# The layer norm's scaling moved from VectorE to GpSimd in a fused two-layer transformer kernel

## The edit

`make_y` moves from VectorE's program to GpSimd's, where each of its eight calls stands right behind the power that it needs, and is taken out of VectorE's order. `take_shift`, which overwrites x on VectorE, gains a wait for the y of its stage. The operations and their operands stay as they were.

```diff
             def inverse_stds(stage, n, w):
...
+            def make_y(stage, n):
+                pool.wait_ge(rstd_ready, STAT_NO[stage, n, "y"] + 1)
+                for t in range(TT):
+                    ins = pool.tensor_scalar(y[:, n, t, :], x[:, n, t, :], mean_var["y"][:, n, t, 0:1], rstd["y"][:, n, t:t + 1],
+                                             ALU.subtract, ALU.mult)
+                ins.then_inc(y_ready, 1)
...
             inverse_stds(0, 0, "y")
+            make_y(0, 0)
             w_lo(5)
...
             norm_probs(6)
             inverse_stds(0, 1, "y")
+            make_y(0, 1)
             w_lo(9)
             norm_probs(7)
...
             inverse_stds(1, 0, "y")
+            make_y(1, 0)
             norm_probs(24)
...
             inverse_stds(2, 1, "y")
+            make_y(2, 1)
             lin_fold(0, 0)
...
             inverse_stds(3, 0, "y")
+            make_y(3, 0)
             lin_fold(1, 0)
...
@@ VectorE
-            def make_y(stage, n):
-                dve.wait_ge(rstd_ready, STAT_NO[stage, n, "y"] + 1)
-                for t in range(TT):
-                    ins = dve.tensor_scalar(y[:, n, t, :], x[:, n, t, :], mean_var["y"][:, n, t, 0:1], rstd["y"][:, n, t:t + 1],
-                                            ALU.subtract, ALU.mult)
-                ins.then_inc(y_ready, 1)
...
             def take_shift(n):
                 own.after("shift", 3, n)
                 x_ready(3, n)
+                dve.wait_ge(y_ready, Y_NO[3, n] + 1)
...
             w_lo(1)
-            make_y(0, 0)
             yT_lo(0, 0)
...
             shift_sum(2, 1)
-            make_y(2, 1)
             lin_attend(0, 0, 1)
             yT_lo(2, 1)
...
             shift_sum(3, 0)
-            make_y(3, 0)
             lin_attend(1, 0, 1)
             lin_attend(1, 1, 0)
             yT_lo(3, 0)
```

More of the change, by code:

```diff
@@ L1479, in _ @@
             inverse_stds(1, 1, "y")
+            make_y(1, 1)
             h_lo(5)
@@ L1485, in _ @@
             inverse_stds(2, 0, "y")
+            make_y(2, 0)
             h_lo(13)
@@ L1500, in _ @@
             inverse_stds(3, 1, "y")
+            make_y(3, 1)
             prod(20)
@@ L2036, in _ @@
             own_gates()
-            make_y(0, 1)
             inverse_sums(7)
@@ L2121, in _ @@
             maxima(26)
-            make_y(1, 0)
             inverse_sums(25)
@@ L2187, in _ @@
             prod(6)
-            make_y(1, 1)
             h_lo(4)
@@ L2238, in _ @@
             weigh(15)
-            make_y(2, 0)
             prod(16)
@@ L2329, in _ @@
             route1_sides(0)
-            make_y(3, 1)
             route1_above(0)
```

## The program it belongs to

```python
def _layernorm(x, axis=-1, eps=1e-05):
    m = jnp.mean(x, axis=axis, keepdims=True)
    v = jnp.var(x, axis=axis, keepdims=True)
    return (x - m) / jnp.sqrt(v + eps)

x = L0_attn_x                                   # (16, 256, 128)
x = x + _layernorm(_L0_attn_ref(_layernorm(x), ...))
x = x + _layernorm(_L0_ffn_ref(_layernorm(x), ...))
x = x + _layernorm(_L1_attn_ref(_layernorm(x), ...))
x = x + _layernorm(_L1_ffn_ref(_layernorm(x), ...))
```

## Where the time went without the edit

| | before |
|---|---|
| time, median of 3 runs (lowest to highest) | 187.62 us (187.38 to 187.81) |
| the profiled execution: its time, its span on the slowest core | 187.01 us, 185.1 us |
| TensorE matmuls busy | 167.7 us (91%), x1286 |
| VectorE busy | 161.8 us (87%), x498 |
| ScalarE busy | 123.5 us (67%), x319 |
| GpSimd busy | 100.7 us (54%), x134 |

### Profiler output for the unedited kernel

The page is one execution under the profiler, slowest core; times in us unless marked ns, Lnnn a source line. Parts: engine busy times, 40 slices in busy tenths (PEclk is TensorE's granted clock), DMA queues, the critical chain, the costliest instruction groups (busy, mean ns, idle before and its releaser), DMA issues. The chain is left out here.

```text
span 185.1 us, 4032 instructions; the slowest of 8 cores (184.1 to 185.1 us)
## 1 busy us (share of the span) xinstructions
PE 167.7 (91%) x1286; PEld 140.2 (76%) x1286; DVE 161.8 (87%) x498; ACT 123.5 (67%) x319; POOL 100.7 (54%) x134
## 2 busy tenths in 40 slices
PE   7779999999999999999999999997787996889880
PEld 6457787778798788888899999995362495878760
DVE  1379989997989999999999999998898879789995
ACT  3077999997999999984743545670140488998630
POOL 1107976865398687959454007404526626645741
PEclk9999999999999999999999999999997899999996
DMA  4796810003740004400000000000000000000001
GB/s 94 135 300 223 260 55 2 4 2 95 263 127 30 4 0 131 129 0 4 0 0 2 4 2 0 4 0 0 0 0 2 4 0 0 4 0 0 4 0 57
DMA packets 4164, 8.96 MB, mean 48 GB/s; under 512 B 432, under 2 KB 2096, under 8 KB 4144
## 3 DMA queue, kind: packets, MB, share of 16 engines
q1 hardware_dynamic: 3856, 8.58, 16.1%
q10 hardware_dynamic: 288, 0.13, 0.3%
HBM read 8.45 MB, written 0.26 MB: 47 GB/s over the span
## 5 line engine op out<-in xcount | busy, mean ns | idle before, releaser
L1385 POOL TENSOR_SCALAR probs<-probs,inv_sum 128x256 f32<-128x256 f32 x58 | 29.7, 527 | 11.3 <-DVE inv_sum L1646 11.2
L175 PE MATMUL bank<-yT_hi,up_hi 128*128 128x256 f32 x108 | 31.8, 295 | 1.7 <-ACT silu L1065 1.7
L1027 ACT ACTIVATE probs<-bank,neg_max 128x256 f32<-128x256 f32 x64 | 30.0, 492 | 2.0 <-DVE neg_max L1641 1.8
L180 PE MATMUL bank<-yT_lo,up_hi 128*128 128x256 f32 x108 | 30.3, 281 | 0.0
L180 PE MATMUL bank<-yT_hi,up_lo 128*128 128x256 f32 x108 | 30.2, 280 | 0.0
L175 PEld LDWEIGHTS bank<-yT_hi,up_hi 128*128 128x128 f32 x108 | 20.4, 189 | 2.8 <-ACT silu L1065 1.9
L1641 DVE TENSOR_REDUCE neg_max<-bank 128x2 f32<-128x512 f32 x32 | 21.3, 677 | 1.0 <-PE bank L541 0.9
L180 PEld LDWEIGHTS bank<-yT_lo,up_hi 128*128 128x128 f32 x108 | 20.3, 188 | 0.2 <-DVE yT_lo L1559 0.2
L180 PEld LDWEIGHTS bank<-yT_hi,up_lo 128*128 128x128 f32 x108 | 20.4, 189 | 0.0
L1140 ACT ACTIVATE hw_hi<-h 128x512 fp32r<-128x512 f32 (+1 forms) x24 | 14.6, 614 | 8.0 <-DVE h L1846 6.4
L1359 POOL TENSOR_TENSOR rstd_branch<-var_eps,const 128x2 f32<-128x2 f32 x8 | 6.7, 838 | 24.1 <-DVE var_eps L1543 24.1
(11 more groups left out here) (224 smaller groups left out, 513.7 us busy)
## 6 DMA issues: line engine op xcount, KB each, us to landing
raw<-in_w SPq DMA_DIRECT2D x9, 576.0 KB, 4.5
raw<-in_w_qkv SPq DMA_DIRECT2D x4, 256.0 KB, 8.1
raw<-in_w_out SPq DMA_DIRECT2D x1, 512.0 KB, 7.2
small<-in_small SPq DMA_DIRECT2D x1, 431.0 KB, 7.8
raw<-in_w_qkv SPq DMA_DIRECT2D x2, 192.0 KB, 8.4
const<-in_const SPq DMA_DIRECT2D x1, 269.0 KB, 7.7
x<-in_x SPq DMA_DIRECT2D x2, 128.0 KB, 5.8
out<-x SPq DMA_DIRECT2D x4, 64.0 KB, 1.6
```

The lines of the kernel that those rows point to most:

```text
L175: pe.matmul(out, wh, xh, start=start, stop=False)
L180: ins = pe.matmul(out, lhs, rhs, start=False, stop=(stop and i == 1))
L1027: ins = act.activation(probs[:, u % 4, q * N:(q + 1) * N], at("score", u)[:, q * N:(q + 1) * N], ACT.Exp, bias=neg_max[:, u % 4, q:q + 1], ...
L1385: ins = pool.tensor_scalar(v, v, inv_sum[:, u % 4, q:q + 1], 1.0, ALU.mult, ALU.mult)
```

## On the chip

Change in run time: +4.7%.

| | before | after |
|---|---|---|
| time, median of four executions | 187.72 us | 196.63 us |
| the four executions | 187.38, 187.62, 187.81, 202.68 us | 196.13, 196.34, 196.92, 199.07 us |
| ratio to before, 95% interval | | 1.0474 (1.0429 to 1.0519) |
| the profiled execution: time, span of the slowest core | 187.01, 185.1 us | 196.92, 195.0 us |
| spans of the eight cores | 184.1 to 185.1 us | 190.8 to 195.0 us |

In some executions, of the kernel before too, some cores were granted a clock near 0.84 and took some 13 to 18 us longer: medians count these executions, ratios leave them out, and cores are compared at a clock of 0.95 or more.

A forecast was written before the change was run, and what follows sets the result against it. TensorE was taken to set its own pace between 60 and 90 us, VectorE much of it in the linear attention. The terms -1.0 + 3 x 0.2 = -0.4 us gave 187.2 us, range 186.3 to 188.1 us.

The forecast's parts named there:

- a pair of about 0.8 us: roughly 0.2 us longer than on VectorE: All eight pairs on GpSimd: 0.35 to 0.45 us per 128x128 instruction estimated, against 0.60 us a pair on VectorE.
- Five pairs lie where TensorE is saturated or the pair is done early; what they free on VectorE buys little.: Pairs outside the start and the linear attention's 132.22 and 144.81 us: not counted in the sum.
- The relief of VectorE, counted at 1.0 us on the path: Linear attention: VectorE freed of 0.6 us at one pair, about 1.1 us at another; 1.0 of 1.7 us reaches the end.
- the transposes' delay: At the start and at two linear attention pairs, the longer pair makes TensorE's work 0.2 us later each, 3 x 0.2 us.
- The strongest way to the other side: VectorE's relief never on the path, three 0.2 us transpose delays, scalings queued on GpSimd: about 188.2 us; slower given 0.31.

## Looking back

### Why the prediction was wrong

The kernel was forecast at 187.2 us and took 196.6 (187.7 before). The main cause is the form of the moved instruction on GpSimd: subtracting a scalar of each partition and multiplying by another takes 0.79 us for 128x128, so a pair takes 1.58 us where VectorE took 0.60. With a form that only multiplies (the mean is not subtracted), 0.37 us each, in the same eight places, the kernel took 190.3 us: 6.4 of the 8.9 us lost were gone. That is a pair of the length forecast, and still 3 us above the forecast, so the price of the pair was not the only step that failed.

- **The step that failed first: "a pair of about 0.8 us: roughly 0.2 us longer than on VectorE."** It was read from GpSimd's scaling of the probabilities, a multiplication by one scalar and a constant at 527 ns for 128x256. That row does price its own form: multiplying alone, the 128x128 pair took 0.72 us. It does not price a subtraction: subtract with a constant second operand took 720 ns for one instruction. So each of the eight pairs was off by some 0.8 us. The Trainium skill's "GPSIMD Engine Reference", section "4.1 Engine selection", has one-input elementwise work on GpSimd at roughly line rate. The multiplying form agrees (372 ns beside VectorE's 342 ns for 128x128); the subtracting ones, 720 and 794 ns at this one size, do not, and the measurement decides.
- **The step that failed next: "Five pairs lie where TensorE is saturated or the pair is done early; what they free on VectorE buys little."** It looked at what VectorE gains and left out what stands behind the pair on GpSimd. The costliest of all, the pair of stage 1 and stream 0, is among these five: on a core with nearly its full clock the time from its power to the next one ahead of y grew from 30.67 to 33.42 us. With this single pair put back on VectorE the kernel took 193.05 us and the stretch 30.71 us. There y is only 0.2 us later behind its power; it is the scaling of the probabilities, queued behind the pair, for which TensorE waits 1.18 us, and the dense TensorE hands that delay to everything. With the eight pairs made on GpSimd only as extra work, y still coming from VectorE, the kernel already took 194.4 us.
- **A second effect in the same stretch was not foreseen at all.** The delay turned the order in which VectorE and GpSimd start their weight splits (each subtracts a weight's high part from the weight), and VectorE's took 2.11 us instead of 0.64. With VectorE's split moved one place ahead it took 0.66 us again, and the stretch lost 1.1 us. The Trainium skill's "SBUF — State Buffer", section "SBUF: two separate sides", describes a port pair that VectorE's instructions with two SBUF inputs and GpSimd's that read SBUF hold in turn, whole instructions long. The traces of the two kernels agree in kind: whichever engine started second was the one that grew, GpSimd's two splits taking 2.27 us before against 1.98 after, VectorE's 2.11 us after. With GpSimd's extra pairs beside VectorE's own, VectorE's started second and both grew (1.14 and 2.28 us).
- **The relief of VectorE, counted at 1.0 us on the path, came to nothing.** The 0.60 us pairs and the 0.51 us wait for the power did go. But VectorE's busy time fell by 1.5 us only, though instructions of 5.5 us had left it; the longer weight split alone took 1.5 us back. And VectorE's order soon asks for the transposed y, and it now stood there: 9.3 us in all on a core with nearly full clock, 1.4 us before. In the linear attention the waits were 2.06 and 1.26 us, more than was freed.
- **In the linear attention the sign of the transposes' delay was right and its size was not; at the start it cost nothing that can be seen.** 0.2 us was forecast for each of the three. On a core with nearly full clock the stretches from the two pairs in the linear attention grew by 1.05 and 0.61 us. At the start, the power ahead of the second pair begins at 25.47 to 26.61 us on the eight cores before and at 25.55 to 26.41 us after.
- **The strongest way to the other side named both mechanisms**, late transposes and scalings queued behind the pairs, at 188.2 us; with 0.2 us for each delay it had 0.6 of the 8.9 us lost.

With the multiplying form and the split moved ahead together, the cores with a clock of 0.97 or more had spans of 184.3 to 185.9 us (median 185.0) against 183.4 to 185.4 us (median 184.4) for the kernel before in the same session. So the length of the pairs and the collision account for nearly all, and the move to GpSimd in itself buys nothing that can be seen.

A part of the loss goes with the clock. The core with nearly full clock became 6.2 us longer; the slowest core, in the same execution, was 9.9 us longer than the slowest before, with its clock granted at 0.952. Between the second pair and the linear attention each stretch took the two cores the same time, within 0.02 us. The last three stretches took the slowest core 1.83, 1.34 and 1.72 us more, and there its clock was granted at 0.77 (135 to 150 us), 0.85 (150 to 168 us) and 0.79 (168 to 180 us), in part the lower of the two levels (1.2 of 2.4 GHz), where the other core had 1.00. So an estimate from these two cores is that the waits themselves make about six of the nine microseconds and the clock the rest. What takes the clock from one core and not from another stays open: both had stood about 1.6 us for y at the start of the linear attention, and no run changed the clock alone.

### What to carry to other kernels

Price an instruction on another engine by a row of the same operation and operands, not only the same name and shape: on GpSimd one TENSOR_SCALAR cost twice another. When an operation moves to an engine with idle time, list what stands behind it in that engine's order and who waits for it, and where the relieved engine next needs the moved result; relief ends at that wait. If a time changes at one spot only, look for two engines whose order of arrival has turned.

### What the runs showed of the hardware that was not expected

GpSimd's TENSOR_SCALAR on 128x128 f32 took 372 ns as multiply by a per-partition scalar and a constant, 720 ns as subtract a scalar and multiply by a constant, and 794 ns as subtract and multiply by two scalars; VectorE's took 342 ns for the last. VectorE's subtraction of two 128x384 tensors in SBUF took 0.64 to 0.66 us when it came ahead of GpSimd's, 2.11 us when it came 0.28 us behind the first of two, and 1.14 us in the kernel with GpSimd's extra pairs, where it came 0.29 us behind. GpSimd's two took 1.98 us in the one case and 2.28 us in the other, as if VectorE's had got in between them there; no run shows why.
